# Two buffers for normalised rows and scatter indices, row addresses read ahead of a wait, and another order of the first jobs of the last stage

## The chip, the cores and the metric

The kernel runs on one core of a Trainium2 chip. The metric is the device time of one execution in microseconds (us), the median of several runs. A span is the time from the first to the last instruction of the one execution that was profiled.

## What is computed

Two layers, each a mixer and a feed-forward part, with a layer norm ahead of each of the four and a residual sum behind it. The input is 16 sequences of 512 tokens with 128 features.

```python
x = L0_attn_x                                  # (16, 512, 128)
x = x + _L0_attn_ref(_layernorm(x), ...)       # a selective scan: 256 channels, 16 states
x = x + _L0_ffn_ref(_layernorm(x), ...)        # 8 experts, one per token, capacity 1536 rows
x = x + _L1_attn_ref(_layernorm(x), ...)       # attention, 16 heads, over few keys
x = x + _L1_ffn_ref(_layernorm(x), ...)        # gated feed-forward
```

The expert part is where rows move: a token's expert is the largest of 8 logits, its place is its rank among the tokens of that expert, and its normalised row goes to that place.

```python
pos = take(cumsum(onehot), chosen_e) - 1
kept = pos < C
buf = zeros((E, C, D)).at[chosen_e, pos_c].add(x_flat * kept)
h = gelu(einsum('ecd,edf->ecf', buf, w1) + b1)
eo = einsum('ecf,efd->ecd', h, w2) + b2
y = eo[chosen_e, pos_c] * (chosen_p * kept)
```

## The kernel before, in words

Every engine has its own program, written out by hand, and semaphores join them. There are three stages.

**Stage 1, the scan** (to about 880 us of the span). The tokens are cut into 8 groups of 1024 (`G` = 8, `KT` = 8 tiles of 128 tokens). A group has 32 slots, one for each half of the channels and each of 16 states. In each slot ScalarE writes `dA` (L769), GpSimd multiplies `dB` (L668), VectorE scans them into `hs` (L1021) and TensorE sums `hs` (L1353). `run_groups` walks pass by pass (0 to 9; the slots of group q are pass q) and slot by slot; after the main operation of a slot an engine does the side jobs that the tables `PE_SIDE`, `ACT_SIDE`, `DVE_SIDE` and `POOL_SIDE` name for it. `AHEAD` says for which group: jobs with -1 belong to the group of the pass before, those with -2 to the one before that. GpSimd's main operation runs 3 slots ahead, ScalarE's one. Once the last group's slots are done, two passes are left in which only side jobs run.

The side jobs around the change, for a group q: `out0 out1` (output projection, L1443), `res0 res1` (L1094) and `pst` (statistics, L1003, L1008) in pass q+1; `ppow` in slot 17 of GpSimd (four small operations, L674 to L680: the power -1/2 of the variance, and minus mean times it); `pn3 pn2 pn1 pn0` in slots 23 to 26 of ScalarE, which write the normalised rows into `xn2` (L774) and, in `pn0`, the token's number beside them (L876); `pt0 pt1` and `px0 px1`, which transpose them; `lg` (router logits, L1458); `lm ex oh cum idx`, at whose end VectorE writes the indices `sidx` (L1146) and the gates `gwt` (L1147). In pass q+2 GpSimd sends the rows to their places with eight indirect DMAs `sc0` to `sc7` (L703), in slots 0, 0, 3, 10, 14, 14, 20 and 20. Its order there is `ppow` of the next group in slot 17, then `sc7 sc5` of this one in slot 20.

There is one `xn2` and one `sidx`, so each `pn` of group q waits until all 8 scatters of group q-1 have landed (`s_scat`), and so does the operation that writes `sidx`.

**Stage 2, the experts** (to about 1050 us). VectorE works out a table of 39 units of 256 rows (L1166 to L1188). SyncE then loads the weights of the first four units (`weights`, L582), waits until all 64 scatters have landed (L586), and for each of the first four units reads the address of its rows from the table into a register (`value_load`) and issues the load `xe` (L587). After that it loads the constants of stage 3, and then for each further unit waits for a free buffer, reads two registers and issues two loads.

**Stage 3, attention and the last feed-forward** (to the end). The tokens are in 4 blocks j of 16 sequences by 128 tokens, each block in 4 units of 4 sequences. Ahead of the units of a block its `chunk`s 0 to 3 (statistics on VectorE, L1232 to L1246; `nrA` on GpSimd, L731; four normalising operations on ScalarE, L908) and its jobs must be done: `t0` to `t3` transpose the normalised rows of a chunk (L1541), `q0 q1` project them (L1549, L1551; `q0` needs `t0 t1`, `q1` needs `t2 t3`), `r`, `k`, `g` and `v` make keys and values. A job is a TensorE part and a ScalarE copy of its bank (L936). The two banks `pA` are used in turn by place in `A_JOBS`, so a job waits for the copy of the job two places before it. `run_last` does block 0 ahead of the first unit; the jobs of block j+1 are spread over the units of block j by `A_PLACES`, and those of the fourth place (`jobs(3)`) come last in a unit. In the first unit (t = 0) the chunks 2 and 3 of block 1 are normalised by ScalarE right ahead of these (`row_chunk(1)`). VectorE's `scores` (L1266) need `k1`.

Of the kernel before, what the change touches and what calls it, by code (L numbers as in the profile page):

```python
# [49 lines left out]
def prog(nc, P):  # L50
# [13 lines left out]
    TOK = B * L  # L64
# [23 lines left out]
    with ctx:  # L88
# [8 lines left out]
        def sem(n):  # L97
            return ctx.enter_context(nc.semaphore(n))
# [86 lines left out]
        xn2 = sb("xn2", [128, KT, RW])  # L185
# [5 lines left out]
        zero = xn2[:, :, :].rearrange("p k d -> p (k d)")  # L191
# [17 lines left out]
        sidx = sb("sidx", [128, KT], i32)  # L209
# [102 lines left out]
        s_scat = sem("s_scat")  # L312
# [62 lines left out]
        A_JOBS = "t0 t1 q0 t2 t3 q1 r0 r1 k0 k1 g0 g1 g2 g3 v0 v1 v2".split()  # L375
# [34 lines left out]
        A_PLACES = [["", "", "t0 t1", "q0 t2 t3"], ["q1", "r0 r1", "k0 k1", "g0 g1"], ["g2 g3", "v0", "", ""], ["v1", "v2", "", ""]]  # L410

        def run_last(chunk, job, unit, rows_ahead=0):
# [5 lines left out]
            for i in range(B // BQ):  # L418
                chunk(0, i)
                for name in ["t0", "t1 q0", "t2", "t3"][i].split():  # L420
                    job(0, name)
# [100 lines left out]
        def _(sp):  # L522
# [22 lines left out]
            def side(q, name):  # L545
                kind, k = name[:4], int(name[4:])
                if kind == "zero" and not q.least(1):
                    if k == 0:
                        sp.wait_ge(s_zr, 1)
                    if k < ZC:  # L550
                        sp.dma_start(slots_in[k * 128 * KT:(k + 1) * 128 * KT, :].rearrange("(p r) d -> p (r d)", p=128),
                                     zero).then_inc(s_zero, 16)
                    else:
                        sp.dma_start(tok_out[(k - ZC) * 128 * KT:(k - ZC + 1) * 128 * KT, :].rearrange("(p r) d -> p r d", p=128),
                                     xn2[:, :, 0:D]).then_inc(s_zero, 16)
# [29 lines left out]
            def rows(t):  # L585
                at = sp.value_load(unit_tab[0:1, t:t + 1], min_val=0, max_val=SLOTS - UR)  # L586
                sp.dma_start(xe[t % RING][:, :, :], slots_in[bass.ds(at, UR), :].rearrange("(k p) d -> p k d", p=128)  # L587
                             ).then_inc(s_xe[t % RING], 16)
# [3 lines left out]
            sp.wait_ge(s_scat, 16 * TILES)  # L592
            for t in range(RING):
                rows(t)
# [4 lines left out]
            for t in range(RING, UNITS):  # L599
                weights(t)  # L600
                rows(t)
# [23 lines left out]
        def _(pool):  # L625
# [21 lines left out]
            pool.memset(xn2[:, :, 0:D], 0.0)  # L647
            pool.memset(xn2[:, :, D:RW], float(TOK)).then_inc(s_zr, 1)
# [33 lines left out]
            def side(q, name):  # L682
# [12 lines left out]
                if name[:2] == "sc":  # L695
                    if not q.least(1):
                        pool.wait_ge(s_zero, 16 * (ZC + ZT))
                    for i in range(4):
# [4 lines left out]
                    pool.indirect_dma_start(out=slots_in, out_offset=bass.IndirectOffsetOnAxis(ap=sidx[:, k:k + 1], axis=0),  # L703
                                            in_=xn2[:, k, :], in_offset=None,
                                            bounds_check=SLOTS - 1, oob_is_err=False).then_inc(s_scat, 16)
# [42 lines left out]
        def _(act):  # L748
# [112 lines left out]
            def side_post(q, name):  # L861
# [7 lines left out]
                if name[:2] == "pn":  # L869
                    act.wait_ge(POST_POOL.sem, POST_POOL.upto(q, "ppow"))  # L870
                    if q.least(1):
                        act.wait_ge(s_scat, 16 * KT * q)
                    else:
                        act.wait_ge(s_zero, 16 * (ZC + ZT))
                    if name == "pn0":
                        act.activation(xn2[:, :, D], tokb[:, :], ACT.Identity, bias=tokq[:, q.off:q.off + 1], scale=1.0)  # L876
                    normed(POST_ACT, q, int(name[2]), xn2[:, :, 0:D], rstd2, nmr2)
# [120 lines left out]
        def _(dve):  # L998
# [85 lines left out]
            def side_post(q, name):  # L1084
# [47 lines left out]
                if name == "idx":  # L1132
# [11 lines left out]
                    if q.least(1):  # L1144
                        dve.wait_ge(s_scat, 16 * KT * q)
                    done(dve.tensor_tensor(sidx[:, :], srow[:, :], lost[:, :], ALU.add))  # L1146
# [195 lines left out]
        def _(pe):  # L1342
# [86 lines left out]
            def side_post(q, name):  # L1429
# [17 lines left out]
                if name in ("pt0", "pt1"):  # L1447
# [3 lines left out]
                    job(POST_PE, q, name, transposed(xn2[:, :, 0:D], c))  # L1451
# [253 lines left out]
```

## Time and profile before

| | |
|---|---|
| median of 3 runs | 1464.92 us (1463.86 to 1467.84) |
| the profiled execution | 1462.4 us, of it 1460.5 us span |
| TensorE busy | 1159.3 us, granted clock 0.905 of full speed on average |
| VectorE busy | 1099.4 us |
| GpSimd busy | 831.0 us |
| ScalarE busy | 805.5 us |
| stage 1, to the first `xe` landed | about 881 us |
| stage 2 | about 170 us |
| stage 3 | about 410 us |

An engine's busy share is a mean over stages with different limits: GpSimd works only in stage 1, and TensorE is the busiest engine in stages 2 and 3. So the table says little alone; the rows below are read stage by stage, around the waits that the change touches.

### The profile page before, as it was taken

The page shows a single profiled execution, that of the slowest core. Times are in us where ns is not written, and L with a number is a line of the kernel's source. Part 1 is how long each engine was busy: PE and PEld are TensorE (multiplying, and loading weights), DVE is VectorE, ACT ScalarE, POOL GpSimd, SP SyncE. Part 2 cuts the span into 40 slices and gives each one's busy share as a digit, 9 for nine tenths or more (in the row PEclk, how much of TensorE's full clock was granted, in tenths as well). Part 3 has the DMA queues.
Part 4 walks back from the last instruction along what each step waited for, and adds up shares of the span by engine and source line. Part 5 has one row for each costly group of instructions (what it writes and reads, how often), then busy time and mean ns, then how long its engine had stood idle before and what let it go on. Part 6 is the DMA issues. An engine that isn't in the chain of part 4 may idle for free.

```text
span 1460.5 us, 19483 instructions
## 1 busy us (share of the span) xinstructions
PE 1159.3 (79%) x6544; PEld 856.2 (59%) x6544; DVE 1099.4 (75%) x1559; ACT 805.5 (55%) x1198; POOL 831.0 (57%) x551
## 2 busy tenths in 40 slices
PE   5687797977977869779677727999667898899887
PEld 2254565656655646467456616888556566576555
DVE  2499899999999989999999621222258888977881
ACT  2657585685774857757655413434235645545442
POOL 2498788998997989889889632444420201200000
PEclk9799898998998979989898858999858999999999
DMA  5585425135243341352343024666410100000000
GB/s 149 197 299 184 189 94 196 66 125 207 93 172 127 117 182 66 123 208 86 145 160 121 6 71 136 201 205 202 119 45 8 30 15 15 15 9 15 15 15 22
DMA packets 72862, 162.52 MB, mean 111 GB/s; under 512 B 7664, under 2 KB 51843, under 8 KB 60486
## 3 DMA queue, kind: packets, MB, share of 16 engines
q1 hardware_dynamic: 68230, 154.49, 31.1%
q0 software_dynamic: 4544, 6.93, 1.3%
q8 instruction: 47, 0.77, 0.2%
q14 instruction: 41, 0.34, 0.1%
HBM read 139.22 MB, written 24.59 MB: 112 GB/s over the span
## 4 chain that ended last, share of the span: by engine, by line
PE 31%; DVE 26%; POOL 16%; issue 12%; ACT 6%; DMA 6%; SPq 2%; POOLq 0%; DVEq 0%; ACTq 0%
DVE hs L1021 12%; POOL dB L668 11%; DMA xe<-slots_in 4%; PE pJ L1417 4%; PE pO L1578 3%; PE pE L1513 3%; PE pY L1353 2%; PE pD L1625 2%; PE pG L1610 2%; POOL slots_in L703 2%; DVE dl L1068 2%; DVE pv L1302 2%; POOL rstd L676 1%; PE pH L1505 1%; PE pY L1384 1%
## 5 line engine op out<-in xcount | busy, mean ns | idle before, releaser
L668 POOL TENSOR_TENSOR dB<-wu,brep 128x1024 f32<-128x1024 f32 x256 | 600.6, 2380 | 32.0 <-DVE hs L1021 30.9
L1021 DVE TENSOR_TENSOR_SCAN hs<-dA,dB 128x1024 f32<-128x1024 f32 x256 | 567.3, 2269 | 26.2 <-ACT dA L769 11.8
L769 ACT ACTIVATE dA<-dl,A 128x1022 f32<-128x1022 f32 x256 | 284.8, 1115 | 154.3 <-DVE hs L1021 152.8
L1353 PE MATMUL pY<-ident,hs 128*128 128x128 f32 x2048 | 278.6, 286 | 57.6 <-DVE yzT L1082 30.8
L1353 PEld LDWEIGHTS pY<-ident,hs 128*128 128x128 f32 x2048 | 246.8, 148 | 106.0 <-DVE hs L1021 38.8
L735 POOL TENSOR_TENSOR rsB<-veB,halfs 128x4 f32<-128x4 f32 x16 | 16.1, 1006 | 260.8 <-DVE nmB L1240 260.8
L718 POOL DMA_INDIRECT tok_out<-ye,tok x78 | 75.8, 972 | 101.5 <-DVE ye L1211 86.9
L1417 PE MATMUL pJ<-xnT,w_tap 128*128 128x512 f32 x256 | 119.3, 610 | 6.0 <-ACT zs L848 2.0
L900 ACT ACTIVATE he<-pH,we 128x256 f32<-128x256 f32 x156 | 68.3, 473 | 90.9 <-PE pH L1505 90.8
L703 POOL DMA_INDIRECT slots_in<-xn,sidx x64 | 64.0, 1001 | 69.0 <-DVE gwt L1147 50.0
L1578 PEld LDWEIGHTS pO<-ident,pv 128*128 128x128 f32 x576 | 73.9, 196 | 20.4 <-issue 12.3
L1203 DVE COPY xeT<-pT 128x256 f32<-128x256 f32 x39 | 16.5, 424 | 91.6 <-PE pT L1495 91.6
L1302 DVE TENSOR_TENSOR pv<-at,vv 128x1152 f32<-128x1152 f32 x64 | 83.0, 1352 | 0.2
L1578 PE MATMUL pO<-ident,pv 128*128 128x128 f32 x576 | 79.4, 285 | 4.4 <-DVE pv L1302 4.3
L1417 PEld LDWEIGHTS pJ<-xnT,w_tap 128*128 128x128 f32 x256 | 47.6, 196 | 57.7 <-issue 57.7
L1505 PE MATMUL pH<-xeT,we 128*128 128x256 f32 x312 | 77.6, 393 | 1.0 <-DVE xeT L1203 1.0
L1513 PE MATMUL pE<-we,he 128*128 128x128 f32 x624 | 75.9, 275 | 0.0
L1373 PE MATMUL pJ<-u,w_b 128*16 128x512 f32 x64 | 42.0, 818 | 40.5 <-ACT wu L829 36.4
L774 ACT ACTIVATE xn<-xres,nmr,rstd 128x128 f32<-128x128 f32 x128 | 54.1, 481 | 35.6 <-DMA slots_in<-xn,sidx 35.5
L1513 PEld LDWEIGHTS pE<-we,he 128*128 128x128 f32 x624 | 72.8, 192 | 0.1
L1373 PE MATMUL pJ<-u,w_dt 128*128 128x512 f32 x128 | 66.2, 645 | 8.0 <-ACT xnT L795 4.8
L966 ACT ACTIVATE sg<-pG 128x512 f32<-128x512 f32 x48 | 28.7, 597 | 68.3 <-PE pG L1610 68.3
(201 smaller groups left out, 1906.1 us busy)
## 6 DMA issues: line engine op xcount, KB each, us to landing
brep<-b_rows SPq DMA_DIRECT2D x96, 1024.0 KB, 5.0
we<-in_experts_dram SPq DMA_DIRECT2D x39, 578.0 KB, 3.9
slots_in<-xn SPq DMA_DIRECT2D x12, 516.0 KB, 8.2
xe<-slots_in SPq DMA_DIRECT2D x39, 129.0 KB
xres<-in_L_attn_x_dram SPq DMA_DIRECT2D x8, 512.0 KB, 4.0
tok_out<-xn SPq DMA_DIRECT2D x8, 512.0 KB, 7.4
gx<-tok_out SPq DMA_DIRECT2D x16, 256.0 KB, 2.9
out_dram<-xres SPq DMA_DIRECT2D x16, 256.0 KB, 2.3
```

Of the source, the lines that this page charges most:

```text
L668: pool.tensor_tensor(dB[i % NM][:, :], wu[g.par][:, h, :], brep[n // 2 % NR][:, n % 2, :], ALU.mult).then_inc(m_mul, 1)
L703: pool.indirect_dma_start(out=slots_in, out_offset=bass.IndirectOffsetOnAxis(ap=sidx[:, k:k + 1], axis=0), in_=xn2[:, k, :], in_offset=Non ...
L718: pool.indirect_dma_start(out=tok_out, out_offset=bass.IndirectOffsetOnAxis(ap=tok[i][:, k:k + 1], axis=0), in_=ye[i][:, k, :], in_offset= ...
L769: act.activation(dA[i % NA][:, :, 1:L], dl[g.par][:, h, :].rearrange("p (b t) -> p b t", b=SEQ)[:, :, 1:L], ACT.Exp, scale=A[:, N * h + n: ...
L1021: dve.tensor_tensor_scan(hs[i % NB][:, :], dA[i % NA][:, :, :].rearrange("p b t -> p (b t)"), dB[i % NM][:, :], 0.0, ALU.mult, ALU.add).th ...
L1302: done(dve.tensor_tensor(pv[l][:, :, :, 0:SL].rearrange("p v h s -> p h v s"), at[t % 2][:, HEADS * l:HEADS * l + HEADS, :].unsqueeze(2).t ...
L1353: last = pe.matmul(pY[:, k, :], hs[i % NB][:, k * 128:(k + 1) * 128], ident[:, :], is_transpose=True, start=(i % N == 0 and k % 4 == 0), s ...
L1373: last = pe.matmul(out[0:rows, :], w[k], src[k][:, c * 512:(c + 1) * 512], start=(k == 0), stop=(k == len(w) - 1))
L1417: last = pe.matmul(out, w_tap[:, k, h * 128:(h + 1) * 128], xnT[q.par][:, c, k:k + L], start=(k == 0), stop=(k == TAPS - 1))
L1505: pe.matmul(pH[k][:, :], w1[i][:, k * 128:(k + 1) * 128], xeT[t.par][:, :], start=True, stop=True).then_inc(e_h, 1)
L1513: last = pe.matmul(pE[t.par][:, i * 128:(i + 1) * 128], he[t.par][:, k, i * 128:(i + 1) * 128], w2[t.ring(RING)][:, k, :], start=(k == 0), ...
L1578: last = pe.matmul(o, pv[l][:, :, :, :].rearrange("p v h s -> p (v h) s")[:, :, k], ident[:, :], is_transpose=True, start=(k == 0), stop=( ...
```

## The change

Three parts.

1. `xn2` and `sidx` exist twice, by the group's parity (`q.par`), and `s_scat` is two semaphores. A `pn` and the write of `sidx` wait, from the third group on, for the scatters of group q-2 in place of q-1. The second group waits for none. Scatters, transposes and the zero fill name the buffer that they use. This takes 4.1 KB more of each partition.
2. SyncE reads the four row addresses of the first four units ahead of the wait for the scatters; the wait is now two waits, one for each semaphore, and the four loads follow them with nothing between. Later units read theirs as before.
3. In stage 3 `A_JOBS` runs t0 t1 t2 t3 q0 q1 in place of t0 t1 q0 t2 t3 q1. Ahead of the first unit the order is chunk 0, chunk 1, t0, chunk 2, t1, chunk 3, t2, t3, q0; it was chunk 0, t0, chunk 1, t1, q0, chunk 2, t2, chunk 3, t3. In the fourth place of `A_PLACES` it is t2 t3 q0 for q0 t2 t3.

```diff
-        xn2 = sb("xn2", [128, KT, RW])
+        xn2 = [sb(f"xn2{i}", [128, KT, RW]) for i in range(2)]
...
-        sidx = sb("sidx", [128, KT], i32)
+        sidx = [sb(f"sidx{i}", [128, KT], i32) for i in range(2)]
...
-        s_scat = sem("s_scat")
+        s_scat = [sem(f"s_scat{i}") for i in range(2)]
...
-        A_JOBS = "t0 t1 q0 t2 t3 q1 r0 r1 k0 k1 g0 g1 g2 g3 v0 v1 v2".split()
+        A_JOBS = "t0 t1 t2 t3 q0 q1 r0 r1 k0 k1 g0 g1 g2 g3 v0 v1 v2".split()
...
-        A_PLACES = [["", "", "t0 t1", "q0 t2 t3"], ["q1", "r0 r1", "k0 k1", "g0 g1"], ["g2 g3", "v0", "", ""], ["v1", "v2", "", ""]]
+        A_PLACES = [["", "", "t0 t1", "t2 t3 q0"], ["q1", "r0 r1", "k0 k1", "g0 g1"], ["g2 g3", "v0", "", ""], ["v1", "v2", "", ""]]
...
-            for i in range(B // BQ):
-                chunk(0, i)
-                for name in ["t0", "t1 q0", "t2", "t3"][i].split():
-                    job(0, name)
+            for step in "rows0 rows1 t0 rows2 t1 rows3 t2 t3 q0".split():
+                if step[:4] == "rows":
+                    chunk(0, int(step[4:]))
+                else:
+                    job(0, step)
...
-            def rows(t):
-                at = sp.value_load(unit_tab[0:1, t:t + 1], min_val=0, max_val=SLOTS - UR)
+            def rows_at(t):
+                return sp.value_load(unit_tab[0:1, t:t + 1], min_val=0, max_val=SLOTS - UR)
+
+            def rows(t, at):
...
-            sp.wait_ge(s_scat, 16 * TILES)
+            first = [rows_at(t) for t in range(RING)]
+            for i in range(2):
+                sp.wait_ge(s_scat[i], 16 * TILES // 2)
             for t in range(RING):
-                rows(t)
+                rows(t, first[t])
...
-                rows(t)
+                rows(t, rows_at(t))
...
-                    if q.least(1):
-                        act.wait_ge(s_scat, 16 * KT * q)
-                    else:
+                    if q.least(2):
+                        act.wait_ge(s_scat[q.par], 16 * KT * (q.off // 2))
+                    elif not q.least(1):
                         act.wait_ge(s_zero, 16 * (ZC + ZT))
...
-                    if q.least(1):
-                        dve.wait_ge(s_scat, 16 * KT * q)
-                    done(dve.tensor_tensor(sidx[:, :], srow[:, :], lost[:, :], ALU.add))
+                    if q.least(2):
+                        dve.wait_ge(s_scat[q.par], 16 * KT * (q.off // 2))
+                    done(dve.tensor_tensor(sidx[q.par][:, :], srow[:, :], lost[:, :], ALU.add))
```

## Rows read from the trace of the kernel before

**Rows 1.** The page's costliest groups: the normalising operations of ScalarE in stage 1.

```profile
L774 ACT ACTIVATE xn<-xres,nmr,rstd 128x128 f32<-128x128 f32 x128 | 54.1, 481 | 35.6 <-DMA slots_in<-xn,sidx 35.5
```

**Rows 2.** Groups of GpSimd, pass 4 (449.4 to 547.2 us): busy, mean, idle before, releasers.

```profile
L668 POOL TENSOR_TENSOR dB<-wu,brep 128x1024 f32<-128x1024 f32 x32 | 74.6, 2366 | 1.6 <-DVE hs L1021 1.4
L703 POOL DMA_INDIRECT slots_in<-xn,sidx x8 | 8.1, 1007 | 7.2 <-DVE gwt L1147 5.6 <-issue 1.1 <-DVE hs L1021 0.2
```

**Rows 3.** Timeline of pass 4: start, duration, instruction, idle before and releaser.

```profile
511.38 1.94 DVE L1068 TENSOR_TENSOR dl<-dl,wu 128x1024 f32<-128x1024 f32 x1
...
515.41 1.65 ACT L774 ACTIVATE xn<-xres,nmr,rstd 128x128 f32<-128x128 f32 x4 [4.97 <-DMA slots_in<-xn,sidx]
...
516.64 13.93 POOL L668 TENSOR_TENSOR dB<-wu,brep 128x1024 f32<-128x1024 f32 x6
...
519.23 2.29 DVE L1021 TENSOR_TENSOR_SCAN hs<-dA,dB 128x1024 f32<-128x1024 f32 x1 [2.45 <-ACT dA L769]
...
523.66 6.68 DVE L1021 TENSOR_TENSOR_SCAN hs<-dA,dB 128x1024 f32<-128x1024 f32 x3 [2.14 <-ACT dA L769]
```

**Rows 4.** Timeline of pass 5, the same place.

```profile
607.99 9.27 POOL L668 TENSOR_TENSOR dB<-wu,brep 128x1024 f32<-128x1024 f32 x4
608.66 9.70 DVE L1068 TENSOR_TENSOR dl<-dl,wu 128x1024 f32<-128x1024 f32 x1
...
621.96 4.65 POOL L668 TENSOR_TENSOR dB<-wu,brep 128x1024 f32<-128x1024 f32 x2 [4.70 <-DVE hs L1021]
```

**Rows 5.** Timeline behind the last scan, the last group's norm.

```profile
844.30 0.20 POOL L680 TENSOR_TENSOR nmr<-mr,negs 128x8 f32<-128x8 f32 x1
...
846.65 0.97 POOL L703 DMA_INDIRECT slots_in<-xn,sidx  x1 [0.30 <-issue]
848.96 2.42 ACT L774 ACTIVATE xn<-xres,nmr,rstd 128x128 f32<-128x128 f32 x6 [16.77 <-DMA slots_in<-xn,sidx]
```

**Rows 6.** The chain that ended last, in order of time, from stage 1 to 2.

```profile
873.16 4.88 DMA slots_in<-xn,sidx
...
878.78 2.13 DMA xe<-slots_in
```

**Rows 7.** Timeline of the start of stage 3.

```profile
1059.61 0.20 POOL L731 TENSOR_TENSOR nrA<-nmA,rsA 128x4 f32<-128x4 f32 x1
...
1061.63 1.09 PE L1541 MATMUL pA<-ident,xnA 128*128 128x128 f32 x4 [14.71 <-ACT xnA L908]
...
1063.25 1.64 ACT L908 ACTIVATE xnA<-xres,nrA,rsA 128x128 f32<-128x128 f32 x4
...
1066.84 0.58 PE L1549 MATMUL pA<-bias,ones 3*128 3x512 bf16 x1 [0.78 <-ACT xnAT L936]
...
1067.47 0.20 POOL L731 TENSOR_TENSOR nrA<-nmA,rsA 128x4 f32<-128x4 f32 x1
...
1071.06 0.60 ACT L936 ACTIVATE q<-pA 128x512 f32<-128x512 f32 x1 [4.37 <-PE pA L1551]
...
1082.69 0.60 ACT L936 ACTIVATE q<-pA 128x512 f32<-128x512 f32 x1 [4.37 <-PE pA L1551]
...
1090.31 2.76 DVE L1266 TENSOR_TENSOR qk<-q,kk 128x576 f32<-128x576 f32 x4 [16.13 <-ACT kk L936]
```

**Rows 8.** Busy time by stretch: PE, PEld, DVE, ACT, POOL, granted clock, DMA, GB/s.

```profile
1080.00:1082.00 2.00, 2.00 (x11) 2.00 (x11) 0.00 (x0) 0.00 (x0) 0.00 (x0) 0.50 0.00 0
...
1092.00:1094.00 2.00, 1.22 (x10) 0.93 (x8) 2.00 (x4) 1.28 (x3) 0.00 (x0) 0.95 0.00 0
```

**Rows 9.** Timeline of stage 3's units t = 0 and 1.

```profile
1108.25 1.65 ACT L908 ACTIVATE xnA<-xres,nrA,rsA 128x128 f32<-128x128 f32 x4 [0.42 <-POOL nrA L731]
...
1111.26 0.63 PE L1541 MATMUL pA<-ident,xnA 128*128 128x128 f32 x4 [0.34 <-ACT q L936]
...
1111.72 1.02 PE L1587 MATMUL pP<-xres,ident 128*128 128x512 f32 x2
...
1116.35 2.00 PE L1551 MATMUL pA<-wq,xnAT 128*128 128x64 f32 x16
```

More of the change, by code:

```diff
@@ L190, in prog @@
         ZT = TOK // (128 * KT)
-        zero = xn2[:, :, :].rearrange("p k d -> p (k d)")
+        zero = xn2[0][:, :, :].rearrange("p k d -> p (k d)")
         mx = sb("mx", [128, KT])
@@ L554, in side @@
                         sp.dma_start(tok_out[(k - ZC) * 128 * KT:(k - ZC + 1) * 128 * KT, :].rearrange("(p r) d -> p r d", p=128),
-                                     xn2[:, :, 0:D]).then_inc(s_zero, 16)
+                                     xn2[0][:, :, 0:D]).then_inc(s_zero, 16)
                 if kind == "late":
@@ L646, in _ @@
                       allow_small_or_imprecise_dtypes=True).then_inc(s_cst, 1)
-            pool.memset(xn2[:, :, 0:D], 0.0)
-            pool.memset(xn2[:, :, D:RW], float(TOK)).then_inc(s_zr, 1)
+            pool.memset(xn2[0][:, :, 0:D], 0.0)
+            pool.memset(xn2[0][:, :, D:RW], float(TOK)).then_inc(s_zr, 1)
             pool.wait_ge(s_cst, 2)
@@ L702, in side @@
                     settle(pool)
-                    pool.indirect_dma_start(out=slots_in, out_offset=bass.IndirectOffsetOnAxis(ap=sidx[:, k:k + 1], axis=0),
-                                            in_=xn2[:, k, :], in_offset=None,
-                                            bounds_check=SLOTS - 1, oob_is_err=False).then_inc(s_scat, 16)
+                    pool.indirect_dma_start(out=slots_in, out_offset=bass.IndirectOffsetOnAxis(ap=sidx[q.par][:, k:k + 1], axis=0),
+                                            in_=xn2[q.par][:, k, :], in_offset=None,
+                                            bounds_check=SLOTS - 1, oob_is_err=False).then_inc(s_scat[q.par], 16)
             run_groups(pool, main, side, POOL_SIDE, lead=3, start=POOL_START)
@@ L870, in side_post @@
                     act.wait_ge(POST_POOL.sem, POST_POOL.upto(q, "ppow"))
-                    if q.least(1):
-                        act.wait_ge(s_scat, 16 * KT * q)
-                    else:
+                    if q.least(2):
+                        act.wait_ge(s_scat[q.par], 16 * KT * (q.off // 2))
+                    elif not q.least(1):
                         act.wait_ge(s_zero, 16 * (ZC + ZT))
                     if name == "pn0":
-                        act.activation(xn2[:, :, D], tokb[:, :], ACT.Identity, bias=tokq[:, q.off:q.off + 1], scale=1.0)
-                    normed(POST_ACT, q, int(name[2]), xn2[:, :, 0:D], rstd2, nmr2)
+                        act.activation(xn2[q.par][:, :, D], tokb[:, :], ACT.Identity, bias=tokq[:, q.off:q.off + 1], scale=1.0)
+                    normed(POST_ACT, q, int(name[2]), xn2[q.par][:, :, 0:D], rstd2, nmr2)
                 if name[:2] == "px":
@@ L1450, in side_post @@
                     pe.wait_ge(POST_ACT.sem, POST_ACT.upto(q, f"pn{2 * c + 1}"))
-                    job(POST_PE, q, name, transposed(xn2[:, :, 0:D], c))
+                    job(POST_PE, q, name, transposed(xn2[q.par][:, :, 0:D], c))
                 if name == "lg":
```

## The prediction

> **What bounds the kernel now.** I read the page's groups of instructions first, for the waits that the change removes: in stage 1 ScalarE's normalising operations sat 35.5 us behind scatters that had not landed [rows 1]. That is a price only where ScalarE is on the path, so I then took the list of waits, which gives seven of these, and went to the timeline of each, with the groups of GpSimd pass by pass beside it.
>
> Inside the scan (passes 2 to 7) six waits of 1.3 to 5.0 us make 18.7 us of the 35.5; pass 4 has the longest [rows 3]. The reader is to see who was late there: GpSimd. Of the 97.8 us of that pass it spent 74.6 on `dB`, 8.1 on scatters, about 6.5 on two norms, and it idled mainly in one stop of 5.6 us in front of the next `sc0`, which waits for VectorE's indices [rows 2]. It stood 1.4 us for a scan to free a buffer. So GpSimd's own work and that one stop make the pass.
>
> Behind the last scan it is different. The seventh wait is 16.77 us long, no main work is left, and the chain that ended last goes through it: output projection, residual, statistics, GpSimd's `ppow`, then two scatters of the group before, their landing, and only then the last group's rows [rows 5]. From there it runs through transposes, logits, indices and eight scatters to the first load of stage 2 [rows 6].
>
> At the start of stage 3 VectorE, done with its statistics, idled 16.13 us for the keys [rows 7]. The path is one of ScalarE and TensorE, job by job. Afterwards TensorE and VectorE take turns on it.
>
> **Part 1, the scan.** I take nothing for the six waits. In pass 4 GpSimd restarted `dB` at 516.64 and made six in 13.93 us, 2.32 each, so the first was there at 518.96. The scan that is put down to ScalarE started at 519.23 [rows 3]: 0.3 us to gain. The next one, 2.14 us late behind ScalarE, would come sooner and put VectorE a scan ahead, but GpSimd has nothing to gain from that up to its stop, where VectorE's short operations get done anyway. All idle of VectorE that is put down to ScalarE at these six places adds up to about 5.4 us, but 2.25 of the first 2.45 in pass 4 fall away by the `dB` above; 3 us is the upper bound. In pass 5 ScalarE's 3.75 us lie under one addition of VectorE that took 9.70 [rows 4]. The lower bound is the slower rival's. The write of `sidx` never waited: the scatters that it asks for were sent eight slots before. What is queued behind the two new waits (ScalarE's next `dA`, VectorE's gates) isn't held: they ask for scatters of a whole pass earlier.
>
> **Part 1, the last group.** `ppow` ends at 844.30 + 0.20 = 844.50. The rows of the last group then need only scatters of group 5, sent in pass 7, and start about 0.1 us later, at 844.6 in place of 848.96 [rows 5]. That is 4.4 us. The two scatters of group 6 now run beside ScalarE and end at 847.62; the first of the last group is due at 864.23 - 4.4 = 859.8, so GpSimd is free by then. Next late behind `ppow` is ScalarE itself, with nothing else queued. Everything from there to stage 2, the table and the weights included, moves as one. TensorE had been idle since 838.7 and does these transposes at the lower clock either way. **-4.4 us.**
>
> **Part 2.** The last scatter landed at 873.16 + 4.88 = 878.04, and the first `xe` load was issued at 878.78 [rows 6]. The 0.74 us hold one read of a register. With the address in hand and two waits to pass I keep 0.1, so 0.65 is gained. The other three reads (the four loads are 1.0 to 1.2 us apart) lie under the first unit's work: its TensorE part is the only thing that waits here. The four reads now sit between the weights' issues, done at 871.3, and 878.04, in a wait of 6.7 us; they cost some 2.6 us there and nothing outside. Without that cover they would be paid in full. **-0.65 us.** Of both the question is whether stage 2 hands them on. Its units wait for loads that are issued when an earlier unit frees a buffer, so its beat follows its own start.
>
> **Part 3, the start of stage 3.** By durations of these rows, all at 1.2 GHz: norm of a chunk 1.64, transposing job 1.1 with some 0.1 to start, copy 0.60, projection with its bias ahead of it 4.2, from 1066.84 to q0's copy [rows 7]. GpSimd has the four chunks ready at 1059.81, 1062.4, 1065.0 and 1067.67, 2.62 apart. Before, ScalarE stood 4.37 us for `q0` while chunks 2 and 3 were ready, twice 3.3 us of norm and transposes followed, and then `q1` for another 4.37.
>
> After: norm 0 ends at 1061.5, norm 1 runs 1062.5 to 1064.15, copy t0 to 1064.7, norm 2 from 1065.1 to 1066.8, copy t1 to 1067.3, norm 3 from 1067.75 to 1069.4, copy t2 to 1069.9. TensorE transposes t3 from 1069.5 to 1070.65, projects q0 to 1074.9 and, as t3's copy is done at 1071.3, q1 right behind it to 1079.1. The copy of q1 starts at 1079.1 where it started at 1082.69 [rows 7]. All that follows to the keys hangs on that copy: **-3.6 us**, and VectorE has the room, as it idled 16.13.
>
> **Part 3, the first unit.** Here the order costs. Before, q0 filled TensorE while ScalarE still normalised chunk 3, from 1108.25 to 1109.90, and the residual began at about 1111.65 [rows 9]. Now t2 goes first (0.6), t3 stands until 1109.95, takes 0.63, and q0 with its bias 2.3, 2.00 of it for its 16 steps at 2.4 GHz [rows 9], so the residual begins at 1112.8. TensorE is on the path there: it hands to VectorE, which was waiting for it. **+1.1 us.** At t = 4 and t = 8 the rows are normalised units earlier; t2 t3 q0 is about 3.5 us of TensorE against 3.65 with the stop of 0.34 for q0's copy. I take 0 for both, with 0.6 (a copy) on either side.
>
> **Sum.** -4.4 - 0.65 - 3.6 + 1.1 = -7.55 us on the profiled execution's 1462.4 us (span 1460.5), so 1454.9. The median of the runs lies 2.5 above that execution, so I add the sum to it: 1464.9 - 7.55 = 1457.4 us.
>
> **Rival 1, the clock.** TensorE now does t3, q0 and q1 without a pause, 9.5 us. If it rises to 2.4 GHz there, the projections cost 2.0 for 3.7 [rows 7, 9] and the keys after them nearly half; half of q1, the r and the k jobs save 3.5, all of them some 5. Against it: in the kernel before q1 kept TensorE busy without pause and the clock stayed at 0.50, that is 1.2 GHz [rows 8], and rose only at 1092, when the g jobs ran [rows 8]. So the nearest row says no. The Trainium skill, TensorE: Matmul & The Clock Gate (What's actually happening), says that the gate follows how busy the engine has been of late; by that rule a longer unbroken run should lift it, and the result would be this rival's. Time 1457.4 - 4 = 1453.4. Chance 0.17.
>
> **Rival 2, a wait in the place of one removed.** The start of stage 3 is 3.6 us earlier but the units re-tie: q0's copy, now the last of ScalarE's jobs, holds back the copy of `oT` in units 0, 4 and 8, about a copy and a stop more each (1 us), and part 3 nets nothing. Then -5.05 + 0.5 is left: 1460.4. Likewise if the scatters still stand before the last group's rows (the change doesn't do what it says), -3.2 is left: 1461.7. For it: TensorE and VectorE do alternate in the units. Against: for unit 0 the rows give 1.1, and the semaphores of both parities are free. Chance 0.13 for the two.
>
> **Rival 3, slower: the addition that stands behind GpSimd.** The same VectorE instruction took 1.94 us in passes 2 to 4 and 9.7 in passes 5 and 6, where it started 0.67 us behind the first of four `dB` in a row and ended 1.1 us behind the last [rows 3, 4]; GpSimd then stood 4.70 for a scan. In passes 2 to 4 a norm of GpSimd breaks its row of `dB` at the right moment. With ScalarE earlier, VectorE gets ahead of GpSimd and could meet a full row in these too. The price is 7.8 us a pass; one pass alone about cancels the gain of the sum, two or three make the kernel slower, by +8 to +16: 1465 + 8 = 1473. Against: ScalarE's `sl0`, which releases that addition, comes ahead of the wait that goes, and GpSimd sets the phase. The Trainium skill, SBUF — State Buffer (SBUF: two separate sides), says that VectorE with two SBUF inputs and GpSimd lock a shared port for a whole instruction; the rows agree that one stands, but show it over four instructions. Chance 0.06.
>
> **How the numbers follow.** Forecast (1457.4, own range 1455 to 1459.5) 0.64, rival 1 0.17, rival 2 0.13, rival 3 0.06. What one measurement can tell from no change is about 0.3%, 4.4 us, so the border is 1460.5. Forecast and rival 1 are faster, with 0.01 left out for the scan's bounds; of rival 2 a part (0.03) is still faster: 0.83. Same: 0.12, slower 0.05, a part of rival 3 being one pass only. The range runs from 1452.0 (rival 1, plus a gain in the scan) to 1461.0.
>
> **What would show it.** Right: ScalarE's waits for scatters gone; the last group's rows start 0.1 us behind `nmr`; scan passes of 97 to 98 us as before; first `xe` issued 0.1 us behind the last landing; q1's copy 19.3 us behind the first norm's start in place of 22.9; stage 2 as long as before; the residual of unit 0 later by 1.1 against its `scores`. Wrong: passes that got shorter by more than a microsecond (ScalarE was on the path), a granted clock of 1.0 before the k jobs, the addition of VectorE at 9.7 us in passes 2 to 4, or a stage 2 that grew by what stage 1 gave.

## The result, and the profile after

| | before | after |
|---|---|---|
| median of the timed runs | 1463.86 us (1460.51 to 1467.84, 7 runs) | 1456.19 us (1452.8 to 1459.36, 7 runs) |
| the profiled execution, of it span | 1462.4, 1460.5 us | 1456.06, 1454.3 us |
| TensorE, VectorE busy | 1159.3, 1099.4 us | 1162.4, 1102.7 us |
| granted TensorE clock, mean | 0.905 | 0.906 |

The ratio is 0.9949, with an interval of 0.993 to 0.9968: 7.5 us faster, 4.7 to 10.2. The kernel before was run again beside it, and its median is now 1 us lower than the one from which the forecast started.

The waits for scatters are gone from ScalarE; of the page's 35.6 us only the last group's wait for its own statistics is left. From the page's costliest groups, to be held against [rows 1]:

```profile
L779 ACT ACTIVATE xn<-xres,nmr,rstd 128x128 f32<-128x128 f32 x128 | 54.0, 481 | 12.9 <-POOL nmr L685 12.9
```

Code lines after the first edits are 5 further on than before, so L774 is L779. In pass 4, where ScalarE had the longest of these waits, GpSimd looks as it did, to be held against [rows 2] (pass 4 is now 451.6 to 548.5 us):

```profile
L673 POOL TENSOR_TENSOR dB<-wu,brep 128x1024 f32<-128x1024 f32 x32 | 74.6, 2366 | 1.0 <-DVE hs L1026 0.9
L708 POOL DMA_INDIRECT slots_in<-xn,sidx x8 | 8.1, 1011 | 6.4 <-DVE gwt L1152 4.8 <-issue 1.4 <-DVE hs L1026 0.2
```

Behind the last scan the order has turned round: the rows are normalised first, and the two scatters of the group before run beside them. From the timeline, to be held against [rows 5]:

```profile
848.14 0.20 POOL L685 TENSOR_TENSOR nmr<-mr,negs 128x8 f32<-128x8 f32 x1
848.38 2.42 ACT L779 ACTIVATE xn<-xres,nmr,rstd 128x128 f32<-128x128 f32 x6 [12.88 <-POOL nmr L685]
849.13 1.06 POOL L708 DMA_INDIRECT slots_in<-xn,sidx  x1 [0.79 <-issue]
```

`nmr` ends at 848.34 and the rows start at 848.38: 0.04 us, where it was 844.50 to 848.96, 4.46 us.

From the chain that ended last, to be held against [rows 6]. The load of the first expert's rows follows the landing of the last scatter (877.63) by 0.20 us in place of 0.74:

```profile
872.60 5.03 DMA slots_in<-xn,sidx
...
877.83 2.21 DMA xe<-slots_in
```

The start of stage 3 in the timeline, to be held against [rows 7]. Before, the first norm starts at 1059.84:

```profile
1059.84 1.65 ACT L908 ACTIVATE xnA<-xres,nrA,rsA 128x128 f32<-128x128 f32 x4 [15.98 <-POOL nrA L731]
```

After, it starts at 1056.86, and `q1`'s copy follows at 1075.85, 18.99 us behind it (before, 22.85):

```profile
1056.86 1.65 ACT L913 ACTIVATE xnA<-xres,nrA,rsA 128x128 f32<-128x128 f32 x4 [15.99 <-POOL nrA L736]
...
1066.42 1.11 PE L1546 MATMUL pA<-ident,xnA 128*128 128x128 f32 x4 [1.52 <-ACT xnA L913]
...
1068.00 3.67 PE L1556 MATMUL pA<-wq,xnAT 128*128 128x64 f32 x16
...
1072.14 3.67 PE L1556 MATMUL pA<-wq,xnAT 128*128 128x64 f32 x16
...
1075.85 0.60 ACT L941 ACTIVATE q<-pA 128x512 f32<-128x512 f32 x1 [3.54 <-PE pA L1556]
...
1083.47 2.76 DVE L1271 TENSOR_TENSOR qk<-q,kk 128x576 f32<-128x576 f32 x4 [12.28 <-ACT kk L941]
```

TensorE runs there from 1066.42 to 1075.8 with hardly a gap. The granted clock (the column behind POOL) stayed at 0.50 all the same and rose where it had risen before, with the later jobs. From the table by stretch, to be held against [rows 8]:

```profile
1074.00:1076.00 2.00, 1.81 (x9) 1.62 (x8) 0.00 (x0) 0.15 (x1) 0.00 (x0) 0.50 0.00 0
...
1086.00:1088.00 2.00, 1.22 (x10) 0.92 (x9) 1.97 (x4) 0.87 (x2) 0.00 (x0) 0.94 0.00 0
```

In the first unit `q0` now comes last, behind `t3`, and the residual `pP` with it. From the timeline, to be held against [rows 9]:

```profile
1101.73 1.65 ACT L913 ACTIVATE xnA<-xres,nrA,rsA 128x128 f32<-128x128 f32 x4 [0.41 <-POOL nrA L736]
...
1103.43 0.66 PE L1546 MATMUL pA<-ident,xnA 128*128 128x128 f32 x4 [1.29 <-ACT xnA L913]
...
1104.34 2.00 PE L1556 MATMUL pA<-wq,xnAT 128*128 128x64 f32 x16
1106.17 1.08 PE L1592 MATMUL pP<-xres,ident 128*128 128x512 f32 x2
...
1110.65 0.89 DVE L1237 BATCH_NORM_STATS2 stB<-pP 128x6 f32<-128x128 f32 x4 [2.43 <-PE pP L1598]
```

TensorE stands 1.29 us for ScalarE's fourth norm, and VectorE 2.43 us for the result. From the first `qk` to this unit's statistics it is 27.18 us, before 25.83. Two waits of VectorE make the difference, one for ScalarE's exponentials (`at`) in unit 0 and one for the result `pP`. The two rows before:

```profile
1098.11 0.75 DVE L1287 TENSOR_REDUCE ad<-at 128x64 f32<-128x576 f32 x1 [1.33 <-ACT at L940]
...
1116.14 0.89 DVE L1232 BATCH_NORM_STATS2 stB<-pP 128x6 f32<-128x128 f32 x4 [1.41 <-PE pP L1593]
```

After, the first of the two is:

```profile
1091.61 0.75 DVE L1292 TENSOR_REDUCE ad<-at 128x64 f32<-128x576 f32 x1 [1.67 <-ACT at L945]
```

So 1.02 us (2.43 for 1.41) come behind the jobs whose order was changed, and 0.34 us (1.67 for 1.33) ahead of them.

The two spans, 6.2 us apart, compare like this. Each interval is between the same two instructions of both profiles:

| interval | before | after | |
|---|---|---|---|
| start to `nmr` of the last group | 844.50 | 848.34 | +3.84 |
| `nmr` to its rows | 4.46 | 0.04 | -4.42 |
| rows to the first `xe` issued | 29.82 | 29.45 | -0.37 |
| first `xe` issued to first norm of stage 3 | 181.06 | 179.03 | -2.03 |
| first norm to `q1`'s copy | 22.85 | 18.99 | -3.86 |
| `q1`'s copy to the first `qk` | 7.62 | 7.62 | 0 |
| first `qk` to the first unit's statistics | 25.83 | 27.18 | +1.35 |
| the rest | 344.4 | 343.7 | -0.7 |

The forecast's steps are in the second, third, fifth and seventh line. The two large ones that don't belong to them, +3.84 in the scan and -2.03 in stage 2, had to be told apart from an effect of the change; that is what the experiments begin with.

### The profile page after: what moved, and what is told of

It reads as the page before. It is cut to its first block, busy times and chain, and to the rows that moved or that the text cites. A ratio compares the mean times of both kernels' runs of the same rounds, so it can differ in the third digit from the quotient of the medians.

```text
span 1454.3 us, 19479 instructions
## 1 busy us (share of the span) xinstructions
PE 1162.4 (80%) x6544; PEld 865.7 (60%) x6544; DVE 1102.7 (76%) x1559; ACT 806.1 (55%) x1198; POOL 831.4 (57%) x551
## 4 chain that ended last, share of the span: by engine, by line
PE 32%; DVE 30%; POOL 14%; issue 11%; ACT 6%; DMA 5%; SPq 2%; POOLq 0%; DVEq 0%; ACTq 0%
DVE hs L1026 14%; POOL dB L673 9%; PE pJ L1422 4%; DMA xe<-slots_in 4%; PE pO L1583 3%; PE pY L1358 3%; PE pE L1518 3%; PE pD L1630 2%; PE pG L1615 2%; DVE dl L1073 2%; POOL slots_in L708 2%; POOL rstd L681 2%; DVE pv L1307 1%; PE pY L1389 1%; PE pJ L1378 1%
## 5 line engine op out<-in xcount | busy, mean ns | idle before, releaser
L774 ACT ACTIVATE dA<-dl,A 128x1022 f32<-128x1022 f32 x256 | 284.9, 1116 | 176.5 <-DVE hs L1026 175.0
L1358 PE MATMUL pY<-ident,hs 128*128 128x128 f32 x2048 | 285.5, 291 | 67.5 <-DVE hs L1026 34.8
L1358 PEld LDWEIGHTS pY<-ident,hs 128*128 128x128 f32 x2048 | 253.4, 151 | 114.6 <-DVE hs L1026 46.3
L1620 PE MATMUL pU<-xnBT,wup 128*128 128x512 f32 x96 | 52.6, 630 | 15.2 <-DVE hh L1322 15.2
L734 POOL TENSOR_TENSOR rsA<-veA,halfs 128x4 f32<-128x4 f32 x16 | 21.5, 1346 | 75.2 <-DVE nmA L1245 75.2
```

What stands on the lines that cost most here:

```text
L774: act.activation(dA[i % NA][:, :, 1:L], dl[g.par][:, h, :].rearrange("p (b t) -> p b t", b=SEQ)[:, :, 1:L], ACT.Exp, scale=A[:, N * h + n: ...
L1358: last = pe.matmul(pY[:, k, :], hs[i % NB][:, k * 128:(k + 1) * 128], ident[:, :], is_transpose=True, start=(i % N == 0 and k % 4 == 0), s ...
```

## The experiments

Each ratio is against runs of the kernel before on the same chip, whose median was 1461.91 us (32 runs) for the first four kernels, 1463.72 (17 runs) for the next four and 1462.5 (11 runs) for the last four. Of these three sets only the first has the changed kernel itself, and the last set ran on another chip. So a later kernel is compared with it through the kernel before, and such a difference carries the intervals of both ratios, 4 to 5 us either way.

**The parts one by one.** My theory was a sum of separate terms; the rival was that one part gives all, or that the parts hinder each other. The first kernel has the two buffers alone, with the addresses and the job order of before:

```diff
-        xn2 = sb("xn2", [128, KT, RW])
+        xn2 = [sb(f"xn2{i}", [128, KT, RW]) for i in range(2)]
...
-        sidx = sb("sidx", [128, KT], i32)
+        sidx = [sb(f"sidx{i}", [128, KT], i32) for i in range(2)]
...
-                    if q.least(1):
-                        act.wait_ge(s_scat, 16 * KT * q)
+                    if q.least(2):
+                        act.wait_ge(s_scat[q.par], 16 * KT * (q.off // 2))
```

> Part 1 alone: two xn2, two sidx, two scatter semaphores; addresses and order of stage 3 as before. Own theory (the seventh wait, behind the last scan, is the whole worth): -4.4 us, ratio 0.997; the last group's rows start within 0.1 us of nmr; the scan's passes stay at 97 to 98.5 us each. Rival, ScalarE on the path in the scan: up to 3 us more, passes shorter by 0.5 us each, -7.4 in all. Rival, scan slower (the first profile of the changed kernel was 3.8 us late at nmr): -4.4 + 3.8, near 0.

Measured: 1458.06 us, 0.9964 (0.9943 to 0.9986), that is -5.3 us. The rows start 0.04 us behind `nmr`, and `nmr` ends at 844.63, where it was before:

```profile
844.67 2.42 ACT L775 ACTIVATE xn<-xres,nmr,rstd 128x128 f32<-128x128 f32 x6 [12.26 <-POOL nmr L681]
```

Most of the gain is this part's.

The second has the addresses read early, and nothing else.

```diff
+            first = [rows_at(t) for t in range(RING)]
             sp.wait_ge(s_scat, 16 * TILES)
             for t in range(RING):
-                rows(t)
+                rows(t, first[t])
```

> Part 2 alone: the four row addresses are read ahead of the wait for the scatters, one semaphore as before. Own theory: from the last landing to the first load of rows 0.1 us in place of 0.74, -0.65 us in all, too small for the timed ratio (0.9996); the four loads some 0.5 to 0.8 us apart in place of 1.0 to 1.2. Rival, the later three loads matter as well (stage 2 was 2.1 us shorter in the first profile of the changed kernel): stage 2 shorter by 2 us, -2.7 us in all.

Measured: 1460.47 us, 1.0002 (0.9981 to 1.0023). A gain of half a microsecond can't be seen in a timed ratio of this width; it can in the chain:

```profile
873.56 4.62 DMA slots_in<-xn,sidx
...
878.34 2.01 DMA xe<-slots_in
```

Landing at 878.18, load at 878.34: 0.16 us in place of 0.74. The step is there, with 0.58 us in this profile and 0.54 in the changed kernel's. The rival, a stage 2 that is 2 us shorter, is not: from the first `xe` issued to the first norm of stage 3 it is 178.36 us here, and 178.25 and 178.32 in the first and the third kernel, which read the addresses as before. The 181.06 of the kernel before is the long one, and so the -2.03 of the table above is not this part's.

The third has the new job order alone, with this and the new `A_JOBS` and `A_PLACES`:

```diff
-            for i in range(B // BQ):
-                chunk(0, i)
-                for name in ["t0", "t1 q0", "t2", "t3"][i].split():
-                    job(0, name)
+            for step in "rows0 rows1 t0 rows2 t1 rows3 t2 t3 q0".split():
```

> Part 3 alone: t0 t1 t2 t3 q0 q1 in stage 3, both ahead of the first unit and in the units. Own theory: keys 3.6 to 3.9 us earlier behind the first norm (26.6 us in place of 30.5), 1.1 to 1.4 us given back in the first unit, nothing at t = 4 and t = 8, -2.5 us in all, ratio 0.998. Rival, all of it given back by the units: 0.

Measured: 1458.6 us, 0.9983 (0.9965 to 1.0002), -2.5 us, with the interval just touching no change. The profile has both halves of it: `q1`'s copy 19.00 us behind the first norm (before 22.85), and 27.20 us from `qk` to the unit's statistics (before 25.83). -3.85 and +1.37 make -2.5.

The fourth is the changed kernel unchanged, beside them.

> The changed kernel again, timed with the parts on the same chip: -7.5 us, ratio 0.995; its profile is the second one for the lengths of the passes. If the 3.8 us that the scan lost up to nmr in the first profile come from the change, they are there again; if they are spread between executions, the second profile lies elsewhere by a microsecond or more.

Measured: 1455.88 us, 0.9956 (0.9937 to 0.9976), -6.4 us. The three parts add up within what such intervals can tell: -5.3 + 0.3 - 2.5 = -7.5. Here `nmr` ends at 847.37, 1 us from the first profile of this kernel and still 2.9 behind the kernel before, so this profile alone doesn't tell a cost of the change from a spread. e1, with the same buffers, has 844.63; more profiles follow.

**The scan.** Were the 3.84 us in front of `nmr` a cost of the freed waits? This kernel keeps ScalarE's wait for the group before in all groups but the last, with both buffers there:

```diff
-                    if q.least(2):
+                    if q.least(1) and q.off < G - 1:
+                        act.wait_ge(s_scat[(q - 1).par], 16 * KT * ((q.off + 1) // 2))
+                    elif q.least(2):
...
```

> The changed kernel, but ScalarE waits in groups 1 to 6 for the scatters of group q-1 again; only the last group is freed. Own theory: the six waits inside the scan cost nothing, so the time is that of the changed kernel (-7 us against before) although ScalarE again stands 15 to 20 us for scatters in the scan; passes 96 to 99 us as in every profile so far. Rival, they were worth something: slower than the changed kernel by up to 3 us.

Measured: 1456.81 us, 0.9965 (0.9945 to 0.9985). The page has the waits back:

```profile
L779 ACT ACTIVATE xn<-xres,nmr,rstd 128x128 f32<-128x128 f32 x128 | 54.1, 481 | 32.9 <-DMA slots_in<-xn,sidx 20.0 <-POOL nmr L685 12.9
```

20.0 us of ScalarE's time, in six waits, and 1.3 us in the ratio against the same kernel without them (0.9956), which is far within the intervals. The times alone can't exclude a few microseconds, the traces narrow it down. Where the last pass's scatters begin (`sc0` of pass 8) says the same. In ten profiles with the waits freed it lay at 825.99 to 830.09, 827.95 on average; in the four with them kept at 827.13, 827.52, 828.63 and 829.05, 828.1 on average. Passes 2 to 6, from `sc0` to `sc0`, take 96.3 to 98.8 us in every kernel. `nmr` ended at 843.27 to 848.34 in the ten, 845.5 on average, and at 845.7 on average in the four. The 3.84 us are within this spread, and so the scan's term is 0 as far as these runs can tell it. VectorE's addition, the centre of the slower rival, is where it was as well: under 2 us in pass 4 of the changed kernel, and 9.7 in pass 5:

```profile
512.88 1.98 DVE L1073 TENSOR_TENSOR dl<-dl,wu 128x1024 f32<-128x1024 f32 x1
...
609.70 9.72 DVE L1073 TENSOR_TENSOR dl<-dl,wu 128x1024 f32<-128x1024 f32 x1
```

**The first unit's cost.** The new order gains ahead of the first unit and costs in it. It can be had for block 0 alone, with the old order for the blocks that are done between units:

```diff
+        JOBS_OF = ["t0 t1 t2 t3 q0 q1 r0 r1 k0 k1 g0 g1 g2 g3 v0 v1 v2".split()] + 3 * ["t0 t1 q0 t2 t3 q1 r0 r1 k0 k1 g0 g1 g2 g3 v0 v1 v2".split()]
...
-        A_PLACES = [["", "", "t0 t1", "t2 t3 q0"], ["q1", "r0 r1", "k0 k1", "g0 g1"], ["g2 g3", "v0", "", ""], ["v1", "v2", "", ""]]
+        A_PLACES = [["", "", "t0 t1", "q0 t2 t3"], ["q1", "r0 r1", "k0 k1", "g0 g1"], ["g2 g3", "v0", "", ""], ["v1", "v2", "", ""]]
```

> The changed kernel, but only block 0 has the new job order; the jobs spread over the units run t0 t1 q0 t2 t3 q1 as before. Own theory: the 3.86 us up to the keys stay and the 1.36 us that the first unit gave back are gone (keys to first statistics of the projection 25.8 us in place of 27.2), nothing else moves: 1.4 us faster than the changed kernel. Rival, the later start in the first unit comes from elsewhere (the keys' copies, the lower clock): it stays at 27.2.

Measured: 1446.51 us (1444.49 to 1455.04, 5 runs), 0.9884 (0.9857 to 0.9911), -17 us: 9.5 to 10.5 more than the changed kernel (0.9949 and 0.9956), where 1.4 were expected. Its profile has VectorE's wait for the result back at 1.41 us, as before. The whole interval from `qk` to the statistics is 27.71 us all the same, not the 25.8 that were expected, because in this execution the granted clock was still 0.50 at 1096 to 1098, 16 us behind `qk`, where it had risen within 4 us in the kernel before. VectorE's wait for ScalarE's `at` is 3.21 us there in place of 1.33. It was run again, beside the last kernels.

> The kernel with the new order in block 0 alone, again: its first timing was 10 us below the changed kernel where 1.4 were expected, with executions from 1444 to 1455. If that was a draw of executions in which TensorE's clock rose early, it is 1 to 3 us below the changed kernel now (1453 to 1455). If it is again 8 or more below, the order spread over the units costs far more than the first unit's 1.4 us.

Measured: 1452.08 us (1443.86 to 1453.23, 6 runs), 0.991 (0.9885 to 0.9935), -13 us. It holds, if smaller: 5.7 to 6.7 us beyond the changed kernel. From the timeline of its first unit:

```profile
1096.75 2.00 PE L1561 MATMUL pA<-wq,xnAT 128*128 128x64 f32 x16
...
1099.53 0.63 PE L1551 MATMUL pA<-ident,xnA 128*128 128x128 f32 x4 [0.34 <-ACT q L946]
...
1099.99 1.02 PE L1597 MATMUL pP<-xres,ident 128*128 128x512 f32 x2
...
1104.42 0.89 DVE L1242 BATCH_NORM_STATS2 stB<-pP 128x6 f32<-128x128 f32 x4 [1.61 <-PE pP L1603]
```

The mechanism that was expected is there, with half of its size. `q0` runs while ScalarE still normalises (from 1096.32), so the residual starts 3.67 us behind the start of that norm; in the changed kernel it is 4.44 (1101.73 to 1106.17). VectorE waits 1.61 us in place of 2.43, and from `qk` to the statistics it is 26.44 us in place of 27.18, 0.74 less where 1.4 were expected.

All 14 profiles say more of that unit. With the old order there VectorE waits 1.40 to 1.64 us for the result in seven of them. With the new one it waits 2.43 us in four, 3.95 in two (e7, e8) and 5.94 in one (e5):

```profile
1110.84 0.89 DVE L1239 BATCH_NORM_STATS2 stB<-pP 128x6 f32<-128x128 f32 x4 [5.94 <-PE pP L1600]
```

In these three the granted clock fell while TensorE did `q0` or the residual (in e5 to 0.57 and then 0.50 from 1102 to 1106), and in none of the seven with the old order. So the new order cost 1.9 us there on average and not 1.0. At the next two places of the order nothing is won: from the statistics of unit 3 to those of 4 and from 7 to 8 it is 48.3 to 49.9 us together with the old order there, in seven profiles, and 48.0 to 49.6 with the new one, in seven. From the first `qk` to the end of the span the old order is 1.6 us shorter on average (372.3 against 373.9).

The profiled executions of these two kernels, 1455.04 and 1453.23 us, are the slowest of their runs, so the executions that were 8.5 us faster, as e6's median was, left no trace. What is on record of them is the granted clock, as a mean over the execution: 0.910 to 0.915 in e6's four fast ones, 0.905 in the slow one, 0.901 to 0.909 in the 16 of the changed kernel; in e9 it is 0.907 to 0.910, and 0.911 in the fastest. Among the 32 executions of the kernel before in the first set, too, the eight with 0.905 or more have a median of 1457.3 us and the seven with 0.900 or less one of 1464.2. So the gain goes along with a higher clock; that the order causes it isn't shown, and where the gain beyond some 2 us comes from stays open.

**Scatters beside weights.** The last scatter takes 4 to 5 us to land, while SyncE's loads of four units' weights (2.3 MB) are under way. Is it these that it waits behind? In the next kernel only the first unit's weights go ahead of the rows:

```diff
-            for t in range(RING):
-                weights(t)
+            weights(0)
...
-            for t in range(RING):
-                rows(t, first[t])
+            rows(0, first[0])
+            rows(1, first[1])
+            for t in range(1, RING):
+                weights(t)
+                if t + 1 < RING:
+                    rows(t + 1, first[t + 1])
```

> The changed kernel, but SyncE issues only the first unit's weights ahead of the wait for the scatters; those of units 1 to 3 follow the first two loads of rows. In the four profiles that were not touched there, the last scatter took 4.3 to 5.0 us to land beside 2.3 MB of weights, while the one before the last group's rows took 2.2. Theory, the weights hold it back: 2.5 us in place of 4.7, first rows issued 2.0 to 2.4 us earlier, -2 us against the changed kernel. Rival, eight scatters in a row need that time by themselves: no change; and if unit 1 then waits for weights, up to 2 us slower.

The chain shows it at once:

```profile
868.36 2.23 DMA slots_in<-xn,sidx
...
870.79 2.23 DMA xe<-slots_in
```

2.23 us for 5.03, and the first rows are asked for 26.7 us behind `nmr` in place of 29.5 (28.6 to 29.2 in the other profiles of the changed scan with four units' weights in flight). Stage 2 is as long as ever (169.4 us from its first transposes to the first gather for stage 3, 169.6 in the changed kernel). So 1.9 to 2.8 us should have come out. Timed it was 1455.41 us, 0.9953 (0.9929 to 0.9977), no better than the changed kernel's 0.9956. I tried it once more on top of the order for block 0:

> New order in block 0 alone, and only the first unit's weights ahead of the wait for the scatters. The last landing again about 2.2 us and first rows 2.2 us earlier; the rest as the kernel with block 0 alone. About 2 us faster than that, if stage 2 doesn't take them back (in the first look at the weights alone it was 169.4 us, as long as in the others).

Measured: 1449.58 us, 0.9904 (0.9884 to 0.9924), beside 0.991 without it: -0.9 us, where 2 were expected. The landing is 2.22 us again, but in this profile stage 2 is 1.65 us longer than in the one without it (170.98 against 169.33 us). That the weights slow the scatters is shown. That the gain reaches the end isn't, and the intervals of both timings are wider than it.

**The clock.** The rival that a longer run lifts the clock did not happen. What would it have been worth? Here TensorE is given transposes that nobody reads, 100 ahead of stage 3 and 6 behind each of `t0`, `t1`, `t2`, which is work added to the computation:

```diff
+            def fill(n):
+                for k in range(n):
+                    pe.transpose(pD[:, 0:128], ident[:, :], ident[:, :])
+            fill(100)
             pe.wait_ge(s_w3, 16 * 7)
...
+                if j == 0 and name in ("t0", "t1", "t2"):
+                    fill(6)
```

> The changed kernel with added work that nobody reads: 100 transposes of the identity behind stage 2 and 6 behind each of t0, t1, t2 of block 0, to keep TensorE's clock at 2.4 GHz over the start of stage 3. It prices rival 1 of the prediction. If the clock stays up: q0 and q1 2.0 us for 3.67 each, r, k and g jobs nearly half, keys at 20 to 21 us behind the first norm in place of 26.6, -5 to -7 us. If it falls all the same, or the added work is late (0.27 us each at 1.2 GHz), no gain or up to 5 us slower.

The profile missed what it was made for. The clock was 1.00 up to 1054 us and fell, before `q0`:

```profile
1054.00:1056.00 2.00, 1.01 (x10) 0.77 (x8) 1.90 (x13) 1.46 (x4) 0.61 (x3) 0.76 0.27 76
1056.00:1058.00 2.00, 1.76 (x9) 1.77 (x10) 1.93 (x11) 1.49 (x5) 1.06 (x2) 0.50 0.22 66
```

TensorE had run out of fillers and stood 3.77 us. Still the timed runs gave 1450.53 us, 0.9908 (0.9882 to 0.9934); the profiled one (1457.47) is the slowest of them and has the lowest mean clock, 0.908 against 0.910 to 0.917, so others may have kept the clock longer. With 130 and 12 fillers there is no such gap:

> The changed kernel with 130 added transposes behind stage 2 and 12 behind each of t0, t1, t2 of block 0 (100 and 6 before; there TensorE stood 3.8 us ahead of t0 and the clock fell at 1055). If the clock now stays at 2.4 GHz through q1: q1's copy at 15.5 to 16.5 us behind the first norm in place of 19.0, keys at 20 to 22 in place of 26.6. If it falls in spite of the added work: 19.0 and 26.6 as before, and the projections' own work doesn't hold it up.

Now it holds. Timeline of `q0` and `q1`, and the stretch around them:

```profile
1064.62 2.00 PE L1560 MATMUL pA<-wq,xnAT 128*128 128x64 f32 x16
...
1066.87 2.00 PE L1560 MATMUL pA<-wq,xnAT 128*128 128x64 f32 x16
...
1068.90 0.60 ACT L941 ACTIVATE q<-pA 128x512 f32<-128x512 f32 x1 [1.65 <-PE pA L1560]
...
1074.07 2.10 DVE L1271 TENSOR_TENSOR qk<-q,kk 128x576 f32<-128x576 f32 x3 [5.58 <-ACT kk L941]
```

```profile
1066.00:1068.00 2.00, 2.00 (x17) 1.71 (x17) 1.93 (x10) 0.60 (x1) 1.18 (x2) 1.00 0.26 78
...
1080.00:1082.00 2.00, 0.75 (x7) 0.60 (x6) 1.16 (x2) 1.99 (x5) 0.00 (x0) 1.00 0.00 0
```

2.00 us a projection in place of 3.67, `q1`'s copy 14.75 us behind the first norm and the first `qk` 19.92 behind it, where the changed kernel has 18.99 and 26.61: 6.7 us earlier. Timed: 1449.74 us, 0.991 (0.9888 to 0.9932), 5.7 to 6.7 us beyond the changed kernel. So a higher clock at that place is worth this much. The rival had priced it at 3.5 to 5 us, but with a rise only half way through `q1`; here the clock is up from the first job on. The change alone doesn't bring it about.

**All three together**: the changed kernel with the order for block 0 alone, the weights behind the rows, and the 130 and 12 fillers.

> Block 0's order alone, weights behind the rows, and the added transposes (130 and 12): the fastest version that the runs point to. The sum of the three against the changed kernel is -1.4 - 2 - 5 = -8 us, if the clock stays up; -3 if it doesn't.

Measured: 1445.38 us (1440.71 to 1449.57), 0.9875 (0.9848 to 0.9901), -18 us: the lowest median of all, and 10.8 us below the changed kernel's; against e6's 0.9884, the same within the intervals. In the profile the last scatter lands in 2.22 us, and `qk` starts 23.22 us behind the first norm: half of the clock's gain, because in this execution the clock fell in the middle of `q1` (2.84 us for its 16 steps, `q0` 2.00), while TensorE had been busy without a pause since 1058.75:

```profile
1060.00:1062.00 2.00, 2.00 (x17) 1.71 (x16) 1.90 (x13) 0.35 (x2) 1.04 (x1) 1.00 0.45 131
1062.00:1064.00 2.00, 2.00 (x14) 2.00 (x15) 1.46 (x10) 0.28 (x1) 0.60 (x3) 0.71 0.30 86
```

## Why the prediction held, and where its terms were off

The forecast was -7.55 us and 1457.4; measured were -7.5 by the ratio and 1456.19. The mechanisms are the forecast's; several sizes are not. As the two profiles have them, the four terms are -4.42 - 0.54 - 3.86 + 1.35 = -7.47 us; their misses have both signs. That the timed difference is 7.5 as well, to a tenth, is luck: its interval is 4.7 to 10.2, and the same kernel timed again gave 6.4.

- **The last group** (forecast -4.4): -4.42 in the profile, and 4.46 us became 0.04 in each kernel with the two buffers. Alone, this part timed -5.3 (-8.3 to -2.0). What was late next was ScalarE itself, as said.
- **The scan** (forecast 0, bounds up to -3): 0. Putting 20.0 us of ScalarE's waits back (e5) doesn't move `sc0` of pass 8 beyond its spread of 4 us, on average by 0.1, and the timed 1.3 us lie within the intervals. In the working 2.25 us of the first wait were to fall away; by its own times it is 2.45 - 0.27 = 2.18, which changes nothing. That the changed kernel's first profile had `nmr` 3.84 us later is the passes' own spread, not a cost: e1, with the same buffers, has it at 844.63.
- **The addresses** (forecast -0.65): -0.54 to -0.58. I had left 0.1 us for the two waits; the way from landing to load takes 0.16 to 0.21. The three further reads, under the first unit's work, gave nothing that shows.
- **The start of stage 3** (forecast -3.6): -3.84 to -3.86 in each of the profiles at the lower clock. Of the 0.27 us, 0.14 were there when `t3`'s transposes ended, 10.67 us behind the start of the first norm where I had 10.81; the rest is in the two projections, the second of which takes 4.14 us from copy to copy and not 4.2.
- **The first unit** (forecast +1.1): +1.35. The place is right, TensorE behind the fourth norm: against the start of that norm the residual begins 0.97 us later (4.44 us for 3.47), and VectorE then waits 2.43 us in place of 1.41, which is 1.02. The other 0.34 us lie ahead of the changed jobs, in VectorE's wait for `at`, and belong to no term of the forecast; e1, with the old order, has 1.74 us there. What the forecast didn't have is that the cost varies: with the clock falling under these jobs the same wait was 3.95 and 5.94 us (e7, e8, e5).
- **Units 4 and 8** (forecast 0, 0.6 either way): nothing beyond the spread.
- **Stage 2** (forecast: handed on): yes, within its spread. From its first transposes to the first gather for stage 3 it takes 167.1 to 171.7 us in all kernels, with no order by part; the longest is the kernel before.

Rival 1 was refused by the right row: in the kernel before, `q1` without a pause had left the clock at 0.50 [rows 8], and 9.4 us without a pause leave it there too. The Trainium skill, TensorE: Matmul & The Clock Gate (What's actually happening), ties the clock to how busy the engine has been of late. Here the measurement decides: at 1066 to 1076 a busy TensorE got no rise, and in e12, at 1062 to 1064, one that was busy lost it; in e11, with the same added work, it stayed. By that rule the forecast would have been 1453.4, and the time is 2.8 us above that. Rival 2 did not come about: the waits did go, and the gain at the start of stage 3 reached the end less the first unit's cost. `q0`'s copy doesn't hold back that of `oT` in unit 0 either: ScalarE stands 1.85 us for TensorE ahead of it. Rival 3 did not come about, as the addition stayed at 1.92 to 1.98 us in passes 2 to 4.

## What to carry to other kernels

Of 35.5 us of one engine's waits for one buffer, only the one behind the last scan was worth anything that these runs can tell, and it was worth 4.4 us: what was left of it once the statistics it also waits for were there. Look for the wait on the chain that ended last, and take the others at zero until the late engine's own row says otherwise. An order of jobs that is right where everything waits for the keys can be wrong in the unit where the same jobs stand ahead of other work, so cost the table place by place. And before trusting a microsecond from one profile, look at the same interval in two more: here the end of the scan alone varied by 4.

## What the runs showed of the hardware

- The last indirect DMA of 128 rows took 4.1 to 5.0 us to land with 2.3 MB of weight loads in flight, and 2.22 to 2.23 in the three kernels where one unit's weights alone were.
- The granted clock at the same code differs between executions. In the first unit of the changed kernel's stage 3 it stayed at 1.00 or fell to 0.50 (27.1 to 27.2, 28.36 or 30.35 us from `qk` to the statistics), and in e12 a fall to 0.71 and then 0.50 with TensorE busy in all of these 2 us. With work that nobody reads put in to hold it, the kernel was 5.7 to 6.7 us faster than the changed one (e11).
- With one register read between the last landing and the first load the way took 0.74 to 0.79 us, without it 0.16 to 0.21, and with the addresses in hand the four loads went out in 2.45 us in place of 4.19.
